# The cross-attentions of a residual megakernel: batch 0 taken ahead of batch 1, and two PSUM copies moved from VectorE to ScalarE

## The chip, the cores and the metric

The kernel runs on 1 core of one Trainium2 chip. The metric is device time in microseconds. The kernel before takes 590.37 us, the median of 3 runs (589.95 to 591.42).

## The reference

x is [2, 512, 128] in fp32: 2 batches (b0 and b1), 512 tokens, 128 channels. Eight sublayers are added to it, each on the layernorm of x (the last has norms of its own):

```python
x = x + xcond0(norm(x), ctx)      # cross-attention, 16 heads of 8, 77 keys
x = x + bitlinear_ffn(norm(x))
x = x + mono_attention(ctx, norm(x))
x = x + fp4_ffn(norm(x))
x = x + xcond2(norm(x), ctx)      # cross-attention
x = x + moe_ffn(norm(x))          # 8 experts, 2 used
x = x + xcond3(norm(x), ctx)      # cross-attention
x = x + local_attention_net(norm(x))   # 2 layers, each with a gelu net

def xcond(query, ctx):            # the three cross-attentions
    q, k, v = heads(query @ Wq.T + bq), heads(ctx @ Wk.T + bk), heads(ctx @ Wv.T + bv)
    s = (q @ k.T * tau + delta) / sqrt(8)
    return merge(softmax(s) @ v) @ Wo.T + bo
```

## The kernel before, in words

The program is one list of 11 stages, k = 0 to 10, and each engine runs its own part of every stage in order, written out by hand; semaphores are the only coupling, and each engine takes its instructions strictly in the order of the code. Stages 0, 4 and 6 are the cross-attentions (`x_pe`, `x_act`, `x_dve`), stage 1 the bitlinear net, 2 the mono attention, 3 the fp4 net, 5 the experts, 7 to 10 the local network. Both batches' x stay in SBUF; work is in tiles of 128 tokens, four to a batch. PSUM has 8 banks of 128x512, four in the program's `bank[0]` and four in `bank[1]`.

*The norm.* `ln_stats` (VectorE: 4 BATCH_NORM_STATS2 at L350, 4 BATCH_NORM_AGGREGATE at L357, veps at L359), then GpSimd's power at L393 gives rstd, then `ln_apply` (VectorE, 4 TENSOR_SCALAR at L377 for each batch). It is done by the stage before: in stage 3 and in stage 5 (`moe_dve`, last loop) VectorE adds b0 to x, measures b0, adds b1, measures b1 and then applies b0 and b1, by `ln_between`.

*The front of a cross-attention.* The PE turns the four normed tiles of a batch (L409) into `bank[b][3]`; ScalarE copies them (L422). Then come the queries: a batch's heads are laid out in two slots (three heads in each of four groups, and one in each of four), so two matmuls (L555) write `bank[b][0]` and `bank[b][1]`; ScalarE adds the bias of slot 0 (L723), VectorE that of slot 1 (L764). For each of b0's four tiles the PE then makes the scores (L563, 16 weight loads with 32 rows each), into all four banks of `bank[t % 2]`: tile 0 and 2 use `bank[0]`, tile 1 and 3 `bank[1]`, which must be free of b1's turned norm and queries. VectorE takes the row maxima (L770, 128x1232). In stages 4 and 6 the PE begins with 4 filler matmuls (`keep_busy`, L399) and turns and queries both batches before the first scores; in stage 0 b0's queries stand ahead of b1's turn.

*The middle.* The maxima are turned (L590) and added to the queries as one more row (L776), the scores are made again with keys on the partitions in 12 pieces (L603), and ScalarE takes their exponentials (L742) into SBUF. The values (L613) sum 12 pieces into two banks per batch, `O_BANK`: pieces 0 to 7 slot 0, pieces 8 to 11 slot 1.

*The back.* Each slot of a batch is copied to SBUF (b0 by VectorE, L780; b1 by ScalarE, L746 to L749), turned (`turn_out`, L621), divided by its sums by VectorE (reciprocal L785, product L789), turned back (`turn_back`, L627), copied to SBUF again (b0 by VectorE in `keep_back`, L797; b1 by ScalarE, L757) and projected (L641). VectorE adds the result to x (L802). In stages 0 and 4 ScalarE also loads the table of the next stage's silu (L752). Behind the first addition VectorE does the norm of the next stage.

*Queues beside them.* SyncE issues the late weights (L2090) when both batches have left stage 5, and GpSimd prepares the third attention's keys and values (L498, L509) in stage 4, behind that stage's two rstd.

Of the kernel before, what the change touches and what calls it, by code (L numbers as in the profile page):

```python
# [12 lines left out]
B, S, D = 2, 512, 128  # L13
# [43 lines left out]
def build(nc, A, packed, out):  # L57
    ctx = ExitStack()
    with ctx:
# [319 lines left out]

        def ln_between(dve, k, b):  # L380

            if k >= len(STAGES):
                return
            ln_stats(dve, k, b)
            if b == 1:
                ln_apply(dve, k, 0)
                ln_apply(dve, k, 1)
# [7 lines left out]
        def keep_busy(dst, n):  # L395


            for _ in range(n):
                te.matmul(dst, ones_sq[:, :], ident[:, :].rearrange("p (a c) -> p a c", a=1).to_broadcast([P, 4, P]),  # L399
                          start=True, stop=True)  # L400
# [141 lines left out]
        def columns_of(b, s, part):  # L542
            ts = tiles_of(b, s, part)
            return slice(ts[0] * P, (ts[-1] + 1) * P)

        def x_pe(pe, k):
# [97 lines left out]
                if s:  # L644
                    ins.then_inc(proj_psum[b], 1)

            if k:
                keep_busy(bank[0][0][:, :], 4)
            turn_normed(pe, k, 0, Y[0])
            if k == 0:  # L650
                pe.wait_ge(w_in["query"], W_ALL["query"])
            if k == 0:
                queries(0)
            turn_normed(pe, k, 1, Y[1])
            if k == 0:
                bitw_pe(pe)
            else:
                queries(0)
            queries(1)
            for t in range(NT):  # L660
                scores_first(t)
            turn_max(0, 0)
            if k == 0:
# [29 lines left out]
            turn_out(0, 1)  # L693
            turn_back(0, 0)
            values(1, 4, 5, 6, 7)
            turn_back(0, 1)
            values(1, 8, 9, 10, 11)
            turn_out(1, 0)
            turn_out(1, 1)
            project(0, 0)  # L700
            project(0, 1)
            turn_back(1, 0)
            project(1, 0)
            for part in range(2):
                turn_back(1, 1, part)
# [12 lines left out]
        def x_act(act, k):  # L718
            i = XC[k]

            def query(b, s):
                act.wait_ge(q_psum[b], SLOTS * i + s + 1)
                sc.activation(qT[b][:, s, :], bank[b][s][:, :], ACT.Identity,  # L723
                              bias=W["a_bq"][:, i, s:s + 1]).then_inc(q_sb[b], 1)

            yT_act(act, k, 0)
            if k == 0:
                query(0, 0)
            yT_act(act, k, 1)
            if k:  # L730
                query(0, 0)
            query(1, 0)
            if k == 0:
                values_act(act, 0)
            for b in range(B):
                for n, (s, g, c0, c1) in enumerate(PIECES):
                    act.wait_ge(s_psum[b], NP * i + n + 1)
                    if i == 1 and n == 7:

                        act.wait_ge(kblk_ready[b], NX)  # L740
                        act.wait_ge(vblk_ready[b], NX)
                    sc.activation(PT[b][n][0:c1 - c0, :], bank[0][n % RING][0:c1 - c0, :], ACT.Exp).then_inc(p_sb[b], 1)  # L742
            if k == 0:
                gauss_act(act)
            act.wait_ge(o_psum[1], SLOTS * i + 1)
            sc.activation(oS[1][:, 0, :], O_BANK[1][0][:, :], ACT.Copy).then_inc(xo_sb[1], 1)  # L746
            act.wait_ge(o_psum[1], SLOTS * (i + 1))
            sc.activation(oS[1][:, 1, 0:2 * P], O_BANK[1][1][:, 0:2 * P], ACT.Copy).then_inc(xo_sb[1], 1)
            sc.activation(oS[1][:, 1, 2 * P:S], O_BANK[1][1][:, 2 * P:S], ACT.Copy).then_inc(xo_sb[1], 1)  # L749
            if k != 6:  # L750

                sc.activation(table[:, :], zeros[:, :], ACT.Silu)  # L752
            for s in range(SLOTS):
                for part in range(PARTS(1, s)):
                    act.wait_ge(back_psum[1], N_XN[1] * i + s + part + 1)
                    cols = columns_of(1, s, part)
                    sc.activation(oS[1][:, s, cols], T_BANK[1][s][part][:, cols], ACT.Copy).then_inc(back_sb[1], 1)  # L757

        def x_dve(dve, k):
            i = XC[k]  # L760
# [31 lines left out]
                                    .rearrange("p (n a) -> p n a", a=1).to_broadcast([P, n, DK]),  # L792
                                    ALU.mult).then_inc(xn_sb[b], 1)

            def keep_back(b, s):
                dve.wait_ge(back_psum[b], N_XN[b] * i + s + 1)
                v.tensor_copy(oS[b][:, s, :], O_BANK[b][s][:, :]).then_inc(back_sb[b], 1)  # L797

            def add(b, part):
                dve.wait_ge(proj_psum[b], PARTS(b, 1) * i + part + 1)  # L800
                ts = tiles_of(b, 1, part)
# [7 lines left out]
            if k == 0:  # L809
                bitw_scale(dve)  # L810
                fp4w_scale(dve, 0)
            bias(1, 1)
            for t in range(NT):
                maxima(0, t, range(GS))
                if t == NT - 1:
                    add_max(0, 0)
# [13 lines left out]
            normalise(0, 1)  # L830
            if k == 0:
                fp4w_scale(dve, 2)
            keep_back(0, 0)
            keep_back(0, 1)
            normalise(1, 0)
            normalise(1, 1)
            add(0, 0).then_inc(x_done[0], 1)
# [459 lines left out]
        def fp4_dve(dve, k):  # L1297
# [29 lines left out]
            scale(1, 1)  # L1327
            add(0)
            fp4_round(dve, 1, 2)
            ln_between(dve, k + 1, 0)  # L1330
            add(1)
            ln_between(dve, k + 1, 1)

        HQ = NT + 1

# [195 lines left out]
        def moe_dve(dve, k):  # L1531
# [41 lines left out]
            for e in range(E_N):  # L1573
                for f in range(EC):
# [18 lines left out]
                                                      bank[b][3][:, :].rearrange("p (t d) -> p t d", d=D), ALU.add))  # L1593
                    if e:
                        add(e - 1, f)
            for b in range(B):
                add(E_N - 1, b)
                ln_between(dve, k + 1, b)

# [720 lines left out]
```

## Time and profile before

| what | value |
|---|---|
| median of 3 runs | 590.37 us (589.95 to 591.42) |
| the profiled execution's own time | 588.28 us |
| its span, first to last instruction | 586.5 us |
| mean granted TensorE clock | 0.965 of full |
| PE busy | 521.4 us (89%) |
| VectorE (DVE) busy | 384.5 us (66%) |
| ScalarE (ACT) busy | 261.7 us (45%) |
| GpSimd (POOL) busy | 130.3 us (22%) |

The profiled execution is one run, 2.09 us under the median; its span leaves out 1.8 us around the first and the last instruction. PE is the matmul stream, PEld the weight loads beside it. Busy shares are over the whole span, through stages with different limits, and filler matmuls count as busy, so the share of an engine doesn't say what a stage waits for; the timelines do. In a timeline row the first number is the start, the second the time from the first start to the last end of so many merged instructions, and what stands in brackets is the idle time before it and who ended it. The clock is given as a share of 2.4 GHz.

### The profile page before, as it was taken

Reading aid. Unit: us, or ns where it says so; the run is one execution under the profiler, and the core shown is the slowest. Engines: PE = TensorE matmul, PEld = TensorE weight load, DVE = VectorE, ACT = ScalarE, POOL = GpSimd, SP = SyncE. Lnnn points to the kernel's source line nnn. Section 1 sums busy time; section 2 is a strip of 40 time slices with the busy share of each in tenths; the row PEclk is TensorE's granted clock in tenths of the full one; section 3 lists DMA queues with packets and bytes.
Section 4 is the critical chain, followed back from the end, with each engine's and each line's share of the span. In section 5 each row is a group of like instructions: output and inputs, shape, how many; then the busy total and the mean of one; then the engine's idle time right before and its main releaser. Section 6 shows DMA issues by size and latency. Waiting matters only on the chain. (4 is left out here: it accounts for less than half of the span.)

```text
span 586.5 us, 9743 instructions
## 1 busy us (share of the span) xinstructions
PE 521.4 (89%) x3848; PEld 340.4 (58%) x3849; DVE 384.5 (66%) x889; ACT 261.7 (45%) x574; POOL 130.3 (22%) x153
## 2 busy tenths in 40 slices
PE   4899879967899999999989799978899799988897
PEld 3555357635455466666664456567765366667754
DVE  5877986998766845544695699735453599544452
ACT  2165665423265322222245455456742544466641
POOL 4731113100200000000150177810010287500010
PEclk9999798778999999999999999989999999989999
DMA  8500000000000000000420000500000000500000
GB/s 303 201 2 1 1 2 0 0 1 1 1 1 2 0 1 2 0 1 0 181 89 1 0 1 1 129 1 2 2 2 0 0 2 17 113 1 3 2 1 36
DMA packets 6087, 16.14 MB, mean 28 GB/s; under 512 B 2144, under 2 KB 3177, under 8 KB 5274
## 3 DMA queue, kind: packets, MB, share of 16 engines
q1 hardware_dynamic: 6042, 15.52, 8.4%
q8 instruction: 30, 0.49, 0.3%
q14 instruction: 15, 0.12, 0.1%
HBM read 11.27 MB, written 0.52 MB: 20 GB/s over the span
## 5 line engine op out<-in xcount | busy, mean ns | idle before, releaser
L393 POOL TENSOR_TENSOR rstd<-veps,neg_half 128x4 f32<-128x4 f32 x20 | 21.2, 1060 | 331.7 <-DVE veps L359 331.7
L1633 POOL TENSOR_TENSOR rotAbuf<-qnbuf,wdT_buf 128x512 f32<-128x512 f32 x32 | 47.7, 1512 | 40.6 <-issue 29.2
L1667 PE MATMUL bank<-late_buf,yT 128*128 128x512 f32 x96 | 44.7, 600 | 7.4 <-ACT yT L1806 4.4
L1521 ACT ACTIVATE big<-bank,w_mb 128x512 f32<-128x512 f32 x32 | 22.0, 687 | 59.5 <-PE bank L1461 59.5
L1581 DVE SCALAR_TENSOR_TENSOR big<-bank,w_mb,big 128x512 f32<-128x512 f32 x32 | 24.0, 750 | 31.4 <-ACT big L1521 31.4
L1944 DVE TENSOR_TENSOR rotBbuf<-qnbuf,wtmp 128x512 f32<-128x512 f32 x32 | 39.2, 1264 | 0.1
L1873 ACT ACTIVATE prT<-bank,mx 128x128 f32<-128x128 f32 x128 | 34.5, 394 | 9.7 <-DVE mx L1960 9.7
L770 DVE TENSOR_REDUCE qnbuf<-bank 128x8 f32<-128x616 f32 (+1 forms) x36 | 35.4, 1011 | 3.8 <-PE bank L563 3.0
L1960 DVE TENSOR_REDUCE mx<-bank 128x4 f32<-128x512 f32 x32 | 20.6, 686 | 22.9 <-PE bank L1732 22.8
L1498 PEld LDWEIGHTS bank<-late_buf,big 128*128 128x128 f32 x256 | 30.6, 192 | 6.6 <-issue 6.5
L1460 PE MATMUL bank<-yT,late_buf 128*128 128x512 f32 x64 | 33.1, 599 | 0.0
L1461 PE MATMUL bank<-yT,late_buf 128*128 128x512 f32 x64 | 32.7, 592 | 0.0
L1667 PEld LDWEIGHTS bank<-late_buf,yT 128*128 128x128 f32 x96 | 16.8, 189 | 25.7 <-issue 13.6
L1498 PE MATMUL bank<-late_buf,big 128*128 128x128 f32 x256 | 31.0, 276 | 0.5 <-ACT qbuf L1529 0.5
L603 PE MATMUL bank<-qbuf,Kg 32*128 32x512 f32 (+2 forms) x144 | 31.0, 637 | 0.5 <-DVE qbuf L776 0.5
L399 PE MATMUL bank<-w_keys,ones_sq 128*128 128x512 f32 x60 | 30.9, 646 | 0.0
L563 PEld LDWEIGHTS bank<-Kg,qbuf 32*128 32x128 f32 x384 | 23.3, 190 | 8.6 <-DVE qnbuf L770 3.6
L563 PE MATMUL bank<-Kg,qbuf 32*128 32x77 f32 (+1 forms) x384 | 27.3, 332 | 0.2
L1854 ACT ACTIVATE qbuf<-bank 128x512 f32<-128x512 f32 x16 | 9.6, 597 | 39.1 <-PE bank L1695 39.1
L1777 PE MATMUL bank<-big,sS 128*64 128x65 f32 x512 | 21.6, 238 | 4.9 <-ACT sS L1882 4.9
L1691 PEld LDWEIGHTS bank<-w_keys,rotAbuf 128*128 128x128 f32 x128 | 15.8, 191 | 16.0 <-POOL rotAbuf L1633 12.8
L1917 DVE TENSOR_REDUCE ss<-prT 128x16 f32<-128x1024 f32 x16 | 19.4, 1210 | 8.2 <-ACT prT L1815 8.2
(306 smaller groups left out, 1151.0 us busy)
## 6 DMA issues: line engine op xcount, KB each, us to landing
late_buf<-in_mL SPq DMA_DIRECT2D x3, 1024.0 KB
big<-big SPq DMA_DIRECT2D x4, 520.0 KB, 5.7
big<-big SPq DMA_DIRECT2D x4, 390.0 KB, 3.8
late_buf<-in_lLqkv SPq DMA_DIRECT2D x1, 1536.0 KB, 6.5
w_keys<-in_keys SPq DMA_DIRECT2D x1, 979.5 KB
w_query<-in_query SPq DMA_DIRECT2D x1, 768.0 KB, 6.9
late_buf<-in_lLw SPq DMA_DIRECT2D x1, 682.0 KB, 8.6
X<-in_x SPq DMA_DIRECT2D x2, 256.0 KB, 5.0
```

The source lines that it names most:

```text
L399: te.matmul(dst, ones_sq[:, :], ident[:, :].rearrange("p (a c) -> p a c", a=1).to_broadcast([P, 4, P]), start=True, stop=True)
L563: ins = te.matmul(to[g][:, c0:c1], qT[b][rows, s, t * P:(t + 1) * P], Kg[i][b][rows, c0:c1], start=True, stop=True)
L603: te.matmul(bank[0][n % RING][0:c1 - c0, :], Kg[i][b][rows, c0:c1], qT[b][rows, s, :], start=True, stop=True).then_inc(s_psum[b], 1)
L770: v.tensor_reduce(Mx[b][:, t, groups[0]:groups[-1] + 1, R_MAX:R_MAX + GS], banks[t % 2 if b == 0 else 1][:, groups[0]:groups[-1] + 1, 0:GK ...
L1460: te.matmul(bank[b][0][:, :], W["mL1"][:, e, f * P:(f + 1) * P], yT[b][:, :], start=True, stop=True)
L1461: te.matmul(bank[b][1][:, :], W["mL2"][:, e, f * P:(f + 1) * P], yT[b][:, :], start=True, stop=True)\
L1498: ins = te.matmul(bank[b][2][:, t * P:(t + 1) * P], big[b][:, at:at + P], W["mL3"][:, e, f, :], start=(f == 0), stop=(f == EC - 1))
L1581: v.scalar_tensor_tensor(out=big[b][:, at:at + S], in0=bank[b][1][:, :], scalar=W["mb2"][:, e, f:f + 1], in1=big2[b][:, (2 + c % 2) * S:(3 ...
L1633: gp.tensor_tensor(rotA[b][:, a, :, :], qn[b][:, a, :, :], tabC[:, t, a:a + 1, :].to_broadcast([P, LH, LD]), ALU.mult)\
L1667: ins = te.matmul(bank[b][j][:, :], yT[b][:, t * P:(t + 1) * P], W["lLqkv"][:, l, j * LHD:(j + 1) * LHD], start=True, stop=True)
L1873: ins = sc.activation(Pn[b][f][:, c * P:(c + 1) * P], bank[b][f][:, c * P:(c + 1) * P], ACT.Exp, bias=mx[b][:, at:at + 1])
L1944: ins = v.tensor_tensor(rotB[b][:, :, :, h * H2:(h + 1) * H2], qn[b][:, :, :, (1 - h) * H2:(2 - h) * H2], tabS[:, t, :, h * H2:(h + 1) * H ...
```

## The change

Seven edits, all in the cross-attentions and the norms ahead of them:
1. Stages 3 and 5, VectorE: b0's norm is applied ahead of b1's statistics (in stage 5 also behind b1's last addition, in stage 3 ahead of b1's addition). `ln_between` remains for stage 1, its guard is gone.
2. Stages 4 and 6, VectorE: b1's norm is applied in `x_dve`, behind the bias of b0's slot 1; the first maximum of b0 stands behind it, ahead of the bias of b1.
3. Stages 4 and 6, PE: b0 is turned, queried and its tile 0 scored before b1 is turned; tiles 1 to 3 follow b1's queries.
4. Filler matmuls: none in stage 4 (4 before), 2 in stage 6 (4 before).
5. Stages 4 and 6, ScalarE: the bias of b0's slot 0 ahead of the copy of b1's turned norm.
6. All three, PE: the values of pieces 8 to 11 of b1 and its first turn out stand ahead of b0's second turn back; b1's first turn back stands between b0's two projections.
7. All three: `keep_back` of b0 is ScalarE's, one slot ahead of b1's keep-out of slot 1 and one behind it, ahead of the table load.

```diff
--- before.py
+++ after.py
@@ -379,8 +379,6 @@
 
         def ln_between(dve, k, b):
 
-            if k >= len(STAGES):
-                return
             ln_stats(dve, k, b)
             if b == 1:
                 ln_apply(dve, k, 0)
@@ -644,20 +642,19 @@
                 if s:
                     ins.then_inc(proj_psum[b], 1)
 
-            if k:
-                keep_busy(bank[0][0][:, :], 4)
+            if k == 6:
+                keep_busy(bank[0][0][:, :], 2)
             turn_normed(pe, k, 0, Y[0])
             if k == 0:
                 pe.wait_ge(w_in["query"], W_ALL["query"])
-            if k == 0:
-                queries(0)
+            queries(0)
+            if k:
+                scores_first(0)
             turn_normed(pe, k, 1, Y[1])
             if k == 0:
                 bitw_pe(pe)
-            else:
-                queries(0)
             queries(1)
-            for t in range(NT):
+            for t in range(1 if k else 0, NT):
                 scores_first(t)
             turn_max(0, 0)
             if k == 0:
@@ -693,13 +690,13 @@
             turn_out(0, 1)
             turn_back(0, 0)
             values(1, 4, 5, 6, 7)
-            turn_back(0, 1)
             values(1, 8, 9, 10, 11)
             turn_out(1, 0)
+            turn_back(0, 1)
             turn_out(1, 1)
             project(0, 0)
+            turn_back(1, 0)
             project(0, 1)
-            turn_back(1, 0)
             project(1, 0)
             for part in range(2):
                 turn_back(1, 1, part)
@@ -724,11 +721,8 @@
                               bias=W["a_bq"][:, i, s:s + 1]).then_inc(q_sb[b], 1)
 
             yT_act(act, k, 0)
-            if k == 0:
-                query(0, 0)
+            query(0, 0)
             yT_act(act, k, 1)
-            if k:
-                query(0, 0)
             query(1, 0)
             if k == 0:
                 values_act(act, 0)
@@ -742,19 +736,27 @@
                     sc.activation(PT[b][n][0:c1 - c0, :], bank[0][n % RING][0:c1 - c0, :], ACT.Exp).then_inc(p_sb[b], 1)
             if k == 0:
                 gauss_act(act)
-            act.wait_ge(o_psum[1], SLOTS * i + 1)
-            sc.activation(oS[1][:, 0, :], O_BANK[1][0][:, :], ACT.Copy).then_inc(xo_sb[1], 1)
-            act.wait_ge(o_psum[1], SLOTS * (i + 1))
-            sc.activation(oS[1][:, 1, 0:2 * P], O_BANK[1][1][:, 0:2 * P], ACT.Copy).then_inc(xo_sb[1], 1)
-            sc.activation(oS[1][:, 1, 2 * P:S], O_BANK[1][1][:, 2 * P:S], ACT.Copy).then_inc(xo_sb[1], 1)
+            def keep_out(s, cols):
+                act.wait_ge(o_psum[1], SLOTS * i + s + 1)
+                sc.activation(oS[1][:, s, cols], O_BANK[1][s][:, cols], ACT.Copy).then_inc(xo_sb[1], 1)
+
+            def keep_back(b, s, part=0):
+                act.wait_ge(back_psum[b], N_XN[b] * i + s + part + 1)
+                cols = columns_of(b, s, part)
+                sc.activation(oS[b][:, s, cols], T_BANK[b][s][part][:, cols], ACT.Copy).then_inc(back_sb[b], 1)
+
+            keep_out(0, slice(0, S))
+            keep_back(0, 0)
+            keep_out(1, slice(0, 2 * P))
+            keep_out(1, slice(2 * P, S))
+            keep_back(0, 1)
             if k != 6:
 
                 sc.activation(table[:, :], zeros[:, :], ACT.Silu)
             for s in range(SLOTS):
                 for part in range(PARTS(1, s)):
-                    act.wait_ge(back_psum[1], N_XN[1] * i + s + part + 1)
-                    cols = columns_of(1, s, part)
-                    sc.activation(oS[1][:, s, cols], T_BANK[1][s][part][:, cols], ACT.Copy).then_inc(back_sb[1], 1)
+                    keep_back(1, s, part)
+
 
         def x_dve(dve, k):
             i = XC[k]
@@ -792,10 +794,6 @@
                                     .rearrange("p (n a) -> p n a", a=1).to_broadcast([P, n, DK]),
                                     ALU.mult).then_inc(xn_sb[b], 1)
 
-            def keep_back(b, s):
-                dve.wait_ge(back_psum[b], N_XN[b] * i + s + 1)
-                v.tensor_copy(oS[b][:, s, :], O_BANK[b][s][:, :]).then_inc(back_sb[b], 1)
-
             def add(b, part):
                 dve.wait_ge(proj_psum[b], PARTS(b, 1) * i + part + 1)
                 ts = tiles_of(b, 1, part)
@@ -809,8 +807,11 @@
             if k == 0:
                 bitw_scale(dve)
                 fp4w_scale(dve, 0)
+            else:
+                ln_apply(dve, k, 1)
+                maxima(0, 0, range(GS))
             bias(1, 1)
-            for t in range(NT):
+            for t in range(1 if k else 0, NT):
                 maxima(0, t, range(GS))
                 if t == NT - 1:
                     add_max(0, 0)
@@ -830,8 +831,6 @@
             normalise(0, 1)
             if k == 0:
                 fp4w_scale(dve, 2)
-            keep_back(0, 0)
-            keep_back(0, 1)
             normalise(1, 0)
             normalise(1, 1)
             add(0, 0).then_inc(x_done[0], 1)
@@ -1327,9 +1326,10 @@
             scale(1, 1)
             add(0)
             fp4_round(dve, 1, 2)
-            ln_between(dve, k + 1, 0)
+            ln_stats(dve, k + 1, 0)
+            ln_apply(dve, k + 1, 0)
             add(1)
-            ln_between(dve, k + 1, 1)
+            ln_stats(dve, k + 1, 1)
 
         HQ = NT + 1
 
@@ -1593,9 +1593,11 @@
                                                       bank[b][3][:, :].rearrange("p (t d) -> p t d", d=D), ALU.add))
                     if e:
                         add(e - 1, f)
-            for b in range(B):
-                add(E_N - 1, b)
-                ln_between(dve, k + 1, b)
+            add(E_N - 1, 0)
+            ln_stats(dve, k + 1, 0)
+            add(E_N - 1, 1)
+            ln_apply(dve, k + 1, 0)
+            ln_stats(dve, k + 1, 1)
```

## Rows read from the trace of the kernel before

**Rows 1.** VectorE's timeline in the front of stage 6: start us, us, engine, line, operation:

```profile
283.96 1.13 DVE L1568 SCALAR_TENSOR_TENSOR X<-bank,comb,X 128x128 f32<-128x128 f32 x4
...
286.53 2.35 DVE L377 TENSOR_SCALAR Y<-X,mv,rstd 128x128 f32<-128x128 f32 x8
...
291.03 0.75 DVE L764 TENSOR_SCALAR qbuf<-bank,w_keys 128x512 f32<-128x512 f32 x1 [2.15 <-PE bank L555]
...
293.56 5.63 DVE L770 TENSOR_REDUCE qnbuf<-bank 128x16 f32<-128x1232 f32 x4
```

**Rows 2.** The other engines' timeline in the front of stage 6:

```profile
284.13 1.01 POOL L393 TENSOR_TENSOR rstd<-veps,neg_half 128x4 f32<-128x4 f32 x1 [91.05 <-DVE veps L359]
...
288.06 0.60 ACT L422 ACTIVATE yT<-bank 128x512 f32<-128x512 f32 x1 [9.54 <-PE bank L409]
...
289.10 3.61 PE L555 MATMUL bank<-yT,w_query 128*128 128x512 f32 x8
...
295.48 0.85 PE L563 MATMUL bank<-Kg,qbuf 32*128 32x231 f32 x16
```

**Rows 3.** Front of stage 4; last, two windows: PE, PEld, DVE, ACT, POOL, clock:

```profile
143.72 1.01 POOL L393 TENSOR_TENSOR rstd<-veps,neg_half 128x4 f32<-128x4 f32 x1 [34.47 <-DVE veps L359]
...
145.50 0.69 DVE L1309 TENSOR_TENSOR X<-X,bank 128x512 f32<-128x512 f32 x1 [1.86 <-PE bank L1385]
...
147.62 2.99 DVE L377 TENSOR_SCALAR Y<-X,mv,rstd 128x128 f32<-128x128 f32 x8
...
155.36 5.62 DVE L770 TENSOR_REDUCE qnbuf<-bank 128x16 f32<-128x1232 f32 x4
...
144.00:147.00 3.00, 3.00 (x10) 1.98 (x10) 1.47 (x5) 0.00 (x0) 0.72 (x1) 0.51 0.01 3
...
155.30:161.00 5.70, 3.83 (x54) 2.91 (x54) 5.59 (x6) 0.38 (x1) 0.00 (x0) 1.00 0.00 0
```

**Rows 4.** The timeline in the back of stage 6, all engines:

```profile
310.68 2.06 ACT L742 ACTIVATE prT<-bank 128x512 f32<-128x512 f32 x4 [2.05 <-PE bank L603]
...
317.97 0.60 ACT L742 ACTIVATE kbuf<-bank 77x512 f32<-77x512 f32 x1
...
318.73 0.42 PEld L627 LDWEIGHTS bank<-w_keys,on 128*128 128x128 f32 x4 [0.85 <-DVE on L789]
...
318.86 0.60 ACT L746 ACTIVATE qbuf<-bank 128x512 f32<-128x512 f32 x1 [0.29 <-PE bank L613]
...
319.32 0.62 PE L613 MATMUL bank<-rotAbuf,Vc 77*32 77x512 f32 x1
...
320.45 0.38 ACT L748 ACTIVATE qbuf<-bank 128x256 f32<-128x256 f32 x1 [1.00 <-PE bank L613]
...
321.16 0.42 PEld L621 LDWEIGHTS bank<-w_keys,qbuf 128*128 128x128 f32 x4 [0.43 <-ACT qbuf L749]
...
321.55 1.86 PEld L641 LDWEIGHTS bank<-w_query,qbuf 128*128 128x128 f32 x16
...
323.34 0.47 PEld L627 LDWEIGHTS bank<-w_keys,qnbuf 128*128 128x128 f32 x4
...
323.65 0.69 DVE L802 TENSOR_TENSOR X<-X,bank 128x512 f32<-128x512 f32 x1
...
324.08 0.60 ACT L757 ACTIVATE qbuf<-bank 128x512 f32<-128x512 f32 x1 [2.97 <-PE bank L627]
...
326.89 0.42 DVE L802 TENSOR_TENSOR X<-X,bank 128x256 f32<-128x256 f32 x1 [1.03 <-PE bank L641]
```

**Rows 5.** ScalarE's table load in the back of stage 4:

```profile
182.94 1.28 ACT L752 ACT_TABLE_LOAD   x1
...
184.23 0.20 ACT L752 ACTIVATE table<-zeros 128x1 f32<-128x1 f32 x1
```

**Rows 6.** B0's queries and their bias in the front of stage 0:

```profile
12.67 3.75 PE L555 MATMUL bank<-yT,w_query 128*128 128x512 f32 x4 [0.73 <-issue]
...
16.54 0.75 DVE L764 TENSOR_SCALAR qbuf<-bank,w_keys 128x512 f32<-128x512 f32 x1 [1.59 <-PE bank L555]
```

## The prediction, made before the changed kernel was run

> **What bounds the kernel now.** I read the page first, then the timelines around the two places that the diff touches, then the granted clock there. No engine is full all the time: the kernel is a chain of stages, and what counts is which wait ends last at each seam. Times below are microseconds of the profiled execution, whose span is 586.5. Call b0 and b1 the two batches, the *front* of a cross-attention the way from the norm to the last row maximum of b0, and the *back* the way from the last exponentials of b1 to the additions to x. There are three cross-attentions: the first (stage 0), the second (stage 4) and the third (stage 6). The front changes in stages 4 and 6, the back in all three.
>
> *Front, stage 6* [rows 1, 2]. VectorE (DVE) adds and measures b0, adds and measures b1, and only then applies both norms, from 286.53. The PE turns both, ScalarE (ACT) copies, the PE makes the queries from 289.10, and VectorE's four maxima run without a gap from 293.56 to 299.19. The reader should see that the rstd of b0 was there at 285.14 (284.13 + 1.01), 1.4 before it was used, and that VectorE is mostly idle from 288.9 to 292.7. *Front, stage 4* [rows 3]: here the idle time is larger. The rstd of b0 is there at 144.73, the addition of b1 has to wait for the PE until 145.50, and the applications start at 147.62.
>
> *Back* [rows 4]. The last exponential of b1 ends at 318.57, but the PE first turns back slot 1 of b0 (318.73), so the last values start at 319.32. The PE then projects both slots of b0 in one piece (from 321.55) although b1's normalised slot waits to be turned back at 323.34; behind that stand ScalarE's copy (324.08), the projections of b1 and VectorE's addition at 326.89.
>
> **Back, step by step** (stage 6; the same order repeats at the same distances in the other two).
> 1. The last four values no longer stand behind the turn back: they start when the last exponential has landed, at 318.65 instead of 319.32.
> 2. ScalarE's copy of slot 1 starts 1.13 behind them (319.32 to 320.45), so 319.78 would do. ScalarE now also has the copy of b0's slot 0 ahead of it: its copy of b1's slot 0 at 318.86 and then that one, each 0.49 behind the other (four exponentials take 2.06, one 0.60), which gives 319.84. So 0.61 of the 0.67 is kept: turn out of slot 1 at 320.55, not 321.16.
> 3. Behind it comes one projection instead of two: 8 of the 16 weight loads, 0.93 of 1.86. Turn back of b1's slot 0 starts at 320.55 + 0.42 + 0.93 = 321.9, not 323.34. ScalarE's copy follows 0.74 later, at 322.64, not 324.08.
> 4. The other projection of b0 runs behind that turn, from 322.35 to 323.3, and VectorE's addition of b0 starts at about 323.5, against 323.65. It gains almost nothing.
> 5. VectorE needs 0.69 for that addition [rows 4] and 1.5 for the statistics behind it (from the end of an addition, 285.09, to the applications, 286.53, and the link) [rows 1], so it comes to b1's first addition at 323.5 + 2.2 = 325.7. The PE has that half ready by about 325.55. Before it was 326.89. From here on VectorE's order is unchanged, and its stretch sets the next stage's start: **1.15 gained per stage**.
>
> The two copies that VectorE loses earn nothing by themselves: it was waiting around them. On ScalarE they cost 0.60 each, hidden in the wait for turned tiles. The bounds: at least the 0.61 of step 2, at most the 1.44 of step 3. I take 1.15, since step 5 names the engine that is last. Three stages: 3.45 (1.8 to 4.3).
>
> In stages 0 and 4 ScalarE also loads a table, and this load now stands between b0's last copy and b1's first. The row shows 1.28 for the load and the next activation 0.01 behind it, ending at 184.43 [rows 5]. b0's last copy ends, on stage 6's scale, at about 321.3, so the load and its dummy are over at 322.8: 0.15 after b1's copy could start, which step 5 still hides. The Trainium skill (ScalarE: Activation LUTs, What ACT_TABLE_LOAD costs) adds a drain and says some 2.66 for a switch of table sets. By that page the copy would start 1.5 late in two stages and most of their gain would be gone: the sum would come to about 589.0, not 587.0. The row has no drain, so I go by the row.
>
> **Front, stage 6.** b0's applications start at 285.24, 1.29 earlier, and take half of 2.35, to 286.36. VectorE then measures b1 (1.44, from 285.09 to 286.53) to 287.8. ScalarE's turned copy is 1.53 behind the start of the applications (286.53 to 288.06): 286.77. It lasts 0.60, the queries start at 287.42, and VectorE's bias is 1.93 behind them (289.10 to 291.03): 289.35 to 290.10. VectorE stands idle for 1.5 ahead of it, and **b1's applications are queued behind this bias**, although their rstd is there at 288.9. So they run from 290.10 to 291.2. The scores of b0 take 0.85, the first maximum runs from 291.25 to 292.65, 2.3 earlier than before. But b1's own chain only begins now: turned copy at 291.66, queries at 292.31, bias at 294.24 to 294.99, and the scores of the second tile, which use b1's banks, land at 296.0. VectorE idles 1.6 in between. The other three maxima take 3 x 1.41, to 300.2, against 299.19: **1.0 lost**. In other words b0's first maximum is early, but the second tile's needs both batches, and the batches now go one behind the other.
>
> **Front, stage 4.** From the start of the applications to the last maximum the new order takes 15.0 (285.24 to 300.2). The start is at 144.83 instead of 147.62. The addition of b1 slides from 145.50 to 145.95, which its slack carries. 144.83 + 15.0 = 159.8, and 0.15 more for transposes at the lower clock that stands there (0.51 of full from 144 to 147) [rows 3]. Before it ended at 160.98: **1.05 gained**. GpSimd's work on the third attention's keys is queued behind b1's rstd and comes 0.45 later; nobody needs it until stage 6. Both fronts together: zero.
>
> The filler matmuls that go (four in stage 4, two of four in stage 6) were not on the path: the transposes wait for VectorE. If their cover is gone it shows in the clock, below. SyncE's queue: the late weights are issued when b1's last expert is added, and this addition (283.96) keeps its place, with nothing new queued on SyncE, so neither queue nor transfer moves; stage 7 is the first to use them, a whole attention later. The removed guard in the helper costs nothing: every call that remains has a next stage.
>
> **Sum.** -3.45 + 1.0 - 1.05 = -3.5, taken as -3.4. The profiled execution took 588.28, 2.1 under the median of the three runs, 590.37. By its own time the change gives 584.9; against the median, 587.0.
>
> **Rivals.**
> - *Part of a front at the lower clock.* The PE is now idle four times for about 1 in each new front, where it was filled. The trace shows the clock at 0.51 from 144 to 147 although the PE is busy throughout [rows 3], so a thin stretch ahead can cost the next. Stage 0 shows what it costs: queries from 12.67 to the bias at 16.54 are 3.87 instead of 1.93 [rows 6]. One such pair in one front: +1.9, **588.9**. Against it: the thin stretch of the maxima from 155.3 to 161 (PE records 3.83 of 5.70, much of it matmuls on 32 rows) kept the full clock [rows 3]. Chance 0.22.
> - *Slower.* The same mechanism over whole fronts: both pairs of queries in each of the two stages at 1.2 GHz, 4 x 1.94, and about 0.3 of transposes per stage, 8.4 in all: **595.4**. The kernel is slower from the point where more than 3.4 of it arrives, that is, two of the four pairs. Chance 0.12.
> - *The back gives half.* If ScalarE, with copies of both batches and the table load, is last instead of VectorE, stages 0 and 4 give 0.15 (step 4's) each instead of 1.15: **589.0**. The row of the load speaks against it [rows 5]. Chance 0.08. The Trainium skill's figure for the table load would lead here.
> - *A low stretch goes away.* Everything behind stage 0 starts 1.15 earlier, and the half-clock stretch at 144 may not come: 3 us at half speed, half of it given back, **585.5**. Chance 0.10.
>
> **Numbers.** The forecast case has 0.48 and gives 587.0. A measurement of this kernel can tell about 0.3%, 1.8 us, from no change: faster means under 588.6, slower above 592.1. Faster is the forecast and the vanished stretch, 0.58; within 0.3% are the partly lost clock and the half back, 0.30; slower 0.12. The range takes in all but the slower case and the lowest bound: 585.2 to 590.6.
>
> **What would show it.** Right: the last values start within 0.1 of the last exponential; b1's first turn back stands about 1.4 earlier in each back; VectorE goes from b0's statistics into b1's addition without a wait; the first maximum of stages 4 and 6 is early and followed by a VectorE gap of some 1.6; from the first application to the last maximum it takes about 15 in both. Wrong: that distance under 14 or above 16, a granted clock under 1 between the first application and the fourth maximum, ScalarE's copy of b1 starting right behind the table load, or a back that gives under 0.6.

## The result, and the profile after

The changed kernel takes **596.23 us**, the median of 4 runs (596.12 to 601.24), against 590.46 (589.95 to 591.42) for 4 runs of the one before: ratio 1.0117 [1.0063, 1.0171]. It is slower, where faster was forecast. Measured again in a later session the ratio was 1.0103 [1.0053, 1.0153]. A ratio compares runs within 1.5% of the fastest of their kernel, a median takes all; where that makes a difference it is said.

The execution profiled took 596.33 us. From its page:

```profile
span 594.5 us, 9719 instructions
...
PE 525.2 (88%) x3836; PEld 343.0 (58%) x3837; DVE 379.4 (64%) x883; ACT 264.7 (45%) x580; POOL 130.4 (22%) x153
...
PEclk9999887977689999999869999979999999989999
```

VectorE lost the two copies (384.5 to 379.4), ScalarE got them (261.7 to 264.7). Nothing grew by the 8.0 that the span grew; what moved is the granted clock, a mean of 0.943 where it was 0.965.

The back, stage 6, all engines (start, us, engine, line, operation):

```profile
325.20 0.60 ACT L736 ACTIVATE kbuf<-bank 77x512 f32<-77x512 f32 x1
...
325.84 0.59 PE L611 MATMUL bank<-rotAbuf,Vc 77*32 77x512 f32 x1
...
327.06 0.67 ACT L741 ACTIVATE qbuf<-bank 128x256 f32<-128x256 f32 x2
...
327.78 0.42 PEld L619 LDWEIGHTS bank<-w_keys,qbuf 128*128 128x128 f32 x4
...
328.17 0.97 PEld L639 LDWEIGHTS bank<-w_query,qbuf 128*128 128x128 f32 x8
...
329.06 0.47 PEld L625 LDWEIGHTS bank<-w_keys,qnbuf 128*128 128x128 f32 x4
...
330.70 0.69 DVE L800 TENSOR_TENSOR X<-X,bank 128x512 f32<-128x512 f32 x1 [0.64 <-PE bank L639]
...
332.82 0.41 DVE L800 TENSOR_TENSOR X<-X,bank 128x256 f32<-128x256 f32 x1
```

These answer to [rows 4]: the last values start 0.04 behind the last exponential (325.80), one projection of 0.97 instead of two stands ahead of b1's turn back (329.06), and VectorE goes from b0's statistics into b1's addition with no wait: 2.12 between the two additions, 3.24 before. The back works as forecast.

The front does not. VectorE in stage 4, and two of the PE's rows:

```profile
140.63 0.68 DVE L1308 TENSOR_TENSOR X<-X,bank 128x512 f32<-128x512 f32 x1
...
141.93 3.71 PE L553 MATMUL bank<-yT,w_query 128*128 128x512 f32 x4 [0.69 <-ACT yT L420]
145.68 0.75 DVE L766 TENSOR_SCALAR qbuf<-bank,w_keys 128x512 f32<-128x512 f32 x1 [2.85 <-PE bank L553]
146.34 1.11 DVE L377 TENSOR_SCALAR Y<-X,mv,rstd 128x128 f32<-128x128 f32 x4
147.48 1.44 DVE L772 TENSOR_REDUCE qnbuf<-bank 128x16 f32<-128x1232 f32 x1
148.70 3.67 PE L553 MATMUL bank<-yT,w_query 128*128 128x512 f32 x4 [0.69 <-ACT yT L420]
152.41 0.75 DVE L766 TENSOR_SCALAR qbuf<-bank,w_keys 128x512 f32<-128x512 f32 x1 [3.49 <-PE bank L553]
```

Both pairs of queries take 3.7, where a pair takes 1.98 at clock 1.00 (stage 6, from 294.59). The granted clock over them is 0.53 and 0.54, so they run at 1.2 GHz nearly throughout. The pair in stage 0 [rows 6] is as long, but the trace of the kernel before gives 1.00 for it (12.67 to 16.42): those rows show the length and not the clock. By stretches, in windows (PE, PEld, DVE, ACT, POOL busy; clock; DMA): in stage 4 from b0's first application to its last maximum, then to b1's last maximum, and the same in stage 6. First the kernel before, then after:

```profile
147.62:160.99 13.37, 11.51 (x91) 6.65 (x89) 9.94 (x16) 3.85 (x5) 3.33 (x7) 1.00 0.00 1
160.99:169.30 8.31, 8.26 (x90) 6.00 (x90) 7.42 (x10) 5.08 (x10) 0.00 (x0) 1.00 0.01 2
286.53:299.19 12.66, 10.31 (x87) 6.09 (x86) 9.31 (x16) 3.85 (x5) 1.76 (x4) 1.00 0.77 298
299.19:307.49 8.30, 8.25 (x90) 6.00 (x90) 7.42 (x10) 5.07 (x10) 7.02 (x13) 1.00 0.01 2
```

```profile
139.60:159.35 19.75, 15.35 (x89) 7.98 (x87) 11.32 (x25) 3.85 (x5) 3.30 (x7) 0.67 0.00 1
159.35:171.36 12.01, 11.95 (x90) 8.40 (x90) 7.51 (x11) 5.11 (x10) 0.00 (x0) 0.58 0.01 1
286.07:302.62 16.55, 11.56 (x86) 6.25 (x86) 10.64 (x24) 3.85 (x5) 5.32 (x13) 0.89 0.62 237
302.62:314.66 12.04, 11.99 (x90) 8.41 (x90) 7.49 (x10) 5.13 (x10) 3.45 (x4) 0.58 0.01 2
```

Two things are to be seen. The fronts run at 0.67 and 0.89 of the clock. And the stretch behind each, in which nothing was edited and the PE is busy for 11.95 of 12.01, runs at 0.58 too: 12.0 instead of 8.3.

Two cautions belong here. In stage 4 the clock was low (0.51 from 138.60 to 139.60) before b0's application at 139.60, the first edited instruction of that front. So the front's edits did not begin that stretch; their part is in what came behind it. And these rows are of one execution: another one of the same kernel, shown under *Once more*, has the low clock in other places.

**Where the 8.0 comes from**, by VectorE's additions in the two traces. At b1's addition ahead of stage 4 the new kernel is 4.9 ahead (140.63 against 145.50 [rows 3]): one back, 1.3, and less of the low clock before it (some 23 us of it up to there, for 33, read off in windows of one microsecond). At b0's addition at the end of stage 4 (187.42 against 185.45) it is 2.0 behind, at that of stage 6 (330.70 against 323.65) 7.05, at b1's there 5.9, and at the end 8.0; most of the last 2 is low clock again (394 to 402 and 524 to 528, before 389 to 393 and 515 to 519).

### The profile page after: what moved, and what is told of

The parts are those of the page before. It is cut to its first block and busy times, and to the rows that moved or that the text cites. A ratio compares the mean times of both kernels' runs of the same rounds, so it can differ in the third digit from the quotient of the medians.

```text
span 594.5 us, 9719 instructions
## 1 busy us (share of the span) xinstructions
PE 525.2 (88%) x3836; PEld 343.0 (58%) x3837; DVE 379.4 (64%) x883; ACT 264.7 (45%) x580; POOL 130.4 (22%) x153
## 5 line engine op out<-in xcount | busy, mean ns | idle before, releaser
L561 PEld LDWEIGHTS bank<-Kg,qbuf 32*128 32x128 f32 x384 | 27.2, 229 | 17.9 <-issue 7.5
L601 PE MATMUL bank<-qbuf,Kg 32*128 32x512 f32 (+2 forms) x144 | 36.3, 726 | 0.7 <-DVE qbuf L778 0.7
L561 PE MATMUL bank<-Kg,qbuf 32*128 32x77 f32 (+1 forms) x384 | 31.5, 386 | 3.6 <-DVE qbuf L766 3.6
L397 PE MATMUL bank<-w_keys,ones_sq 128*128 128x512 f32 x48 | 24.6, 639 | 0.5 <-DVE big L904 0.5
L736 ACT ACTIVATE prT<-bank 128x512 f32<-128x512 f32 x24 | 12.4, 602 | 27.6 <-PE bank L601 27.6
```

Source lines behind the costliest of these rows:

```text
L561: ins = te.matmul(to[g][:, c0:c1], qT[b][rows, s, t * P:(t + 1) * P], Kg[i][b][rows, c0:c1], start=True, stop=True)
L601: te.matmul(bank[0][n % RING][0:c1 - c0, :], Kg[i][b][rows, c0:c1], qT[b][rows, s, :], start=True, stop=True).then_inc(s_psum[b], 1)
```

## The experiments

Call *front* the edits 1 to 5 and *back* the edits 6 and 7. All kernels compute the same; a filler is a matmul into a bank that is free.

**The halves.** e1_back_only is the kernel before with edits 6 and 7, e2_front_only with 1 to 5.

> The back's edits alone (values ahead of turns back, ScalarE copies b0's returns, split projections); fronts and fillers as before. Theory A (the back gives 1.1 in each attention, the front loses the clock): 587.0, that is 3.4 under before, and b0's addition to b1's first addition takes 2.1 instead of 3.24 in all three. Rival B (the back gives nothing outside its own stage, because stages behind it shift against the clock): within 1 of before.

> The fronts' edits alone (norm of b0 applied early, b0 scored ahead of b1's norm, fillers cut); backs as before. Theory A: slower than before by 7 to 10 (598 to 600), with the granted clock under 0.75 in the fronts of stages 4 and 6 and on through the maxima. Rival C (the loss lies in the back's ScalarE copies): within 2 of before.

e1: 584.81 (582.65 to 586.50, 6 runs), **0.9921 [0.9892, 0.9949]**. e2: 595.22 (590.17 to 601.53, 10), 1.0082 [1.0047, 1.0117]. The slowdown is the fronts'. Two things that were expected of e2 did not come. It lies 5.5 over the kernel before by the medians and 4.8 by the ratio, not 7 to 10. And its profiled execution, one of its faster ones (592.87), has no clock under 0.75: the fronts take 16.69 at 0.90 and 15.27 at 1.00, the stretches behind them 8.30 at 1.00 and 9.66 at 0.82. The back alone gives 4.7 by the ratio, and 3.9 by rows: from b1's last maximum to b1's first addition it takes 18.09 for 19.39, 1.30 less in each of three stages. e1 has the lowest median of the study and beats both kernels.

**Is it the order or the clock?** e3_after_filled is the changed kernel with fillers where its PE stands idle. Then it was asked where they are needed: e4 has only the old four at the head.

```diff
@@ x_pe, e3 against after
-            if k == 6:
+            if k:
                 keep_busy(bank[0][0][:, :], 2)
             turn_normed(pe, k, 0, Y[0])
+            if k:
+                keep_busy(bank[1][0][:, :], 1)
...
             if k:
+                keep_busy(bank[1][0][:, :], 1)
                 scores_first(0)
             turn_normed(pe, k, 1, Y[1])
+            if k:
+                keep_busy(bank[1][2][:, :], 1)
...
             queries(1)
+            if k:
+                keep_busy(bank[1][2][:, :], 1)
@@ e4 against after
-            if k == 6:
-                keep_busy(bank[0][0][:, :], 2)
+            if k:
+                keep_busy(bank[0][0][:, :], 4)
```

> The changed kernel with filler matmuls in the gaps of its fronts: 2 ahead of b0's turn, 1 each behind b0's turn, b0's queries, b1's turn and b1's queries, in stages 4 and 6. Theory A (the clock is the loss): the clock stays at 1.00 through both fronts and the time is 587 to 588. Rival D (the serial order itself is the loss, the clock only goes with it): still above 592, with maxima as late as in the changed kernel.

> The changed kernel with the 4 fillers of before put back at the head of both fronts, nothing in the gaps. Theory A with the gaps as cause: fillers at the head help only partly, 590 to 595, the clock still falls in at least one front. Rival E (the removed head fillers alone are the cause): 587 to 588 and a full clock in both fronts.

e3: 586.84 (11), 0.9964 [0.9939, 0.9990]; one of the eleven took 852.99, the others 583.60 to 589.29. e4: 592.21 (585.57 to 598.29, 12), 1.0024 [0.9993, 1.0055]. Windows of e3, the same four stretches:

```profile
140.00:157.41 17.41, 15.90 (x101) 8.46 (x99) 11.33 (x25) 3.85 (x5) 3.30 (x7) 0.93 0.00 1
157.41:165.71 8.30, 8.25 (x90) 6.01 (x90) 7.42 (x10) 5.08 (x10) 0.00 (x0) 1.00 0.01 2
280.33:295.59 15.26, 13.35 (x94) 7.23 (x94) 10.65 (x24) 3.85 (x5) 2.92 (x7) 1.00 0.69 257
295.59:305.30 9.71, 9.66 (x90) 6.70 (x90) 7.41 (x10) 5.08 (x10) 5.83 (x10) 0.82 0.01 3
```

Ten matmuls that compute nothing, six more in stage 4 and four more in stage 6, give back 9.4 by the medians (596.23 less 586.84), 9.0 or 8.2 by the ratios (1.0117 or 1.0103 less 0.9964). They leave the order as it is and only add work, so 8 to 9 of the loss is clock. The clock of 1.00 that was expected in both fronts came in stage 6 alone. What is left against e1, 2.0 (586.84 less 584.81), is the order and what the fillers don't mend, as the 0.93 of the first row and the 0.82 of the last. In e4, with four fillers at each head, the fronts take 18.98 at 0.91 and 17.21 at 0.90, and the stretches behind them 8.3 at 1.00. So the head is not the place, and for two reasons. The clock falls all the same, and in stage 4 the fillers are in the way: they run from 142.22 to 145.82, b0's application begins at 142.55, and ScalarE's turned copy comes 3.74 behind it. In the changed kernel's second profile, with no fillers there, it is 1.54 behind. Some 2.2 of the 18.98 is the fillers' own time.

**What the order costs at full clock.** In e3's stage 6 the clock is 1.00 and VectorE shows the forecast chain:

```profile
280.33 1.11 DVE L377 TENSOR_SCALAR Y<-X,mv,rstd 128x128 f32<-128x128 f32 x4
...
284.54 0.75 DVE L773 TENSOR_SCALAR qbuf<-bank,w_keys 128x512 f32<-128x512 f32 x1 [1.70 <-PE bank L553]
285.20 1.11 DVE L377 TENSOR_SCALAR Y<-X,mv,rstd 128x128 f32<-128x128 f32 x4
286.34 1.44 DVE L779 TENSOR_REDUCE qnbuf<-bank 128x16 f32<-128x1232 f32 x1
289.58 0.75 DVE L773 TENSOR_SCALAR qbuf<-bank,w_keys 128x512 f32<-128x512 f32 x1 [1.80 <-PE bank L553]
291.31 4.28 DVE L779 TENSOR_REDUCE qnbuf<-bank 128x16 f32<-128x1232 f32 x3 [0.97 <-PE bank L561]
```

e5_filled_b1_first puts b1's application ahead of the bias that it was queued behind.

```diff
@@ x_dve, e5 against e3
+            else:
+                ln_apply(dve, k, 1)
             bias(0, 1)
...
             else:
-                ln_apply(dve, k, 1)
                 maxima(0, 0, range(GS))
```

> e3_after_filled with the application of b1's norm ahead of the bias of b0's slot 1, as soon as its rstd is there. If what costs the new front its time at full clock is b1's application queued behind that bias, the way from the first application to the end of the maxima in stage 6 goes from 15.3 to about 14.2, and the kernel gains 2 on e3_after_filled. If the chain turn, query, score of b1 itself is what costs, it stays within 0.4 of 15.3.

589.12 (12), 1.0006 [0.9977, 1.0036]: no gain, and the front of stage 6 takes 15.71 for 15.26, at clock 1.00 in both. Its VectorE rows there:

```profile
281.77 1.11 DVE L377 TENSOR_SCALAR Y<-X,mv,rstd 128x128 f32<-128x128 f32 x4
...
285.41 1.11 DVE L377 TENSOR_SCALAR Y<-X,mv,rstd 128x128 f32<-128x128 f32 x4 [1.12 <-POOL rstd L391]
286.44 0.74 DVE L773 TENSOR_SCALAR qbuf<-bank,w_keys 128x512 f32<-128x512 f32 x1
288.24 1.44 DVE L779 TENSOR_REDUCE qnbuf<-bank 128x16 f32<-128x1232 f32 x1 [1.06 <-PE bank L561]
291.48 0.75 DVE L773 TENSOR_SCALAR qbuf<-bank,w_keys 128x512 f32<-128x512 f32 x1 [1.79 <-PE bank L553]
```

b1's norm is ready earlier and b1's bias comes *later*: 9.71 behind the first application, 9.25 in e3. The PE's order holds b1: its turn stands behind the scores of b0's tile 0, these wait for b0's bias, and the bias now waits for b1's application. My reading of the queue behind the bias was true and not the limit.

**One stage each.** On top of e1: e7 has the new front in stage 4 alone (no fillers there), e12 the same with 2 fillers at the head and one in each of four gaps, e8 the new front in stage 6 alone with its 2.

```diff
@@ e7 against e1 (e8: the same for k == 6, and the end of stage 5)
-            if k == 0:
+            if k in (0, 4):
                 queries(0)
+            if k == 4:
+                scores_first(0)
...
-            ln_between(dve, k + 1, 0)
+            ln_stats(dve, k + 1, 0)
+            ln_apply(dve, k + 1, 0)
             add(1)
-            ln_between(dve, k + 1, 1)
+            ln_stats(dve, k + 1, 1)
```

> The back's edits in all three attentions, the new front in stage 4 alone (no fillers there). Theory A (each new front costs its clock, then the maxima and second scores run at the lower clock until the exponentials): 588 to 592, with the clock low from the front to the end of b1's maxima in stage 4 and full in stage 6's front. By my prediction's own sum for stage 4 (1.05 gained): 583.7.

> The back's edits in all three, the new front in stage 6 alone (2 fillers at its head). Theory A: 587 to 591, clock low somewhere between the front and the end of b1's maxima in stage 6. By my prediction's own sum for stage 6 (1.0 lost): 585.8.

```diff
@@ x_pe, e12 against e7
+            if k == 4:
+                keep_busy(bank[0][0][:, :], 2)
             turn_normed(pe, k, 0, Y[0])
+            if k == 4:
+                keep_busy(bank[1][0][:, :], 1)
...
             if k == 4:
+                keep_busy(bank[1][0][:, :], 1)
                 scores_first(0)
             turn_normed(pe, k, 1, Y[1])
+            if k == 4:
+                keep_busy(bank[1][2][:, :], 1)
...
             queries(1)
+            if k == 4:
+                keep_busy(bank[1][2][:, :], 1)
```

> e7_front_stage4_only with fillers in stage 4's front: 2 at its head and 1 in each of four gaps. If the 8.7 by which that kernel stands over e1_back_only is the clock, nearly all of it goes: 584 to 587, and the way from the front to the end of b1's maxima runs at full clock. If it is the order of the work, the time stays above 590.

e7: 593.54 (584.67 to 595.16, 12); its ratio, 1.0020 [0.9979, 1.0062], leaves out the upper half of its own spread, so the median says more here. Its profiled execution is one of the upper half, 594.83. e8: 586.46 (580.33 to 594.00, 12), 0.9938 [0.9901, 0.9975]. e12: 587.28 (582.32 to 590.62, 12), 0.9973 [0.9941, 1.0006]. Stage 4's front without fillers costs 8.7 over e1, and six fillers bring 6.3 of it back, which is clock; by the ratios these are 5.8 and 2.8. e8 is a miss for Theory A: in the execution profiled its front takes 15.26 and the stretch behind it 8.30, both at 1.00, and the time is near the 585.8 of my prediction's own sum. So the new front of stage 6 can keep the full clock without fillers in its gaps. Windows of e7 (front of stage 4, stretch behind it, and the stretch behind the *unedited* front of stage 6), then e12's front and the stretch behind it:

```profile
143.63:163.71 20.08, 15.28 (x86) 8.18 (x86) 11.46 (x25) 3.85 (x5) 3.30 (x7) 0.66 0.00 1
163.71:173.31 9.60, 9.54 (x90) 6.75 (x90) 7.51 (x11) 5.10 (x10) 0.00 (x0) 0.83 0.01 2
301.91:313.88 11.97, 11.92 (x90) 8.07 (x90) 7.43 (x10) 5.24 (x10) 6.89 (x13) 0.57 0.01 2
```

```profile
141.29:157.09 15.80, 14.29 (x98) 7.58 (x96) 11.47 (x25) 3.85 (x5) 3.30 (x7) 1.00 0.00 1
157.09:166.81 9.72, 9.66 (x90) 6.70 (x90) 7.42 (x11) 5.08 (x10) 0.00 (x0) 0.82 0.01 2
```

The third row of e7 matters: a low stretch can turn up in a stage whose front is the old one, with its four fillers at the head, and behind a front at 1.00. e10, below, has one there too (9.63 at 0.82). The last row of e12 is a miss: full clock was expected up to the end of b1's maxima.

**Fillers in the old order, and fillers late.** e6 is e1 without `keep_busy` ahead of the fronts. e11 is the changed kernel with two fillers where the maxima have thinned the PE, behind `turn_max(0, 0)`.

```diff
@@ e6 against e1
-            if k:
-                keep_busy(bank[0][0][:, :], 4)
@@ e11 against after
             turn_max(0, 0)
+            if k:
+                keep_busy(bank[0][2][:, :], 2)
```

> e1_back_only (old fronts) without any filler at the head of the fronts in stages 4 and 6. If the fillers that were cut are what held the clock, it falls here too, in stage 4 above all, and the time is 588 or more. If the old order's own work is dense enough, it stays within 1 of e1_back_only's 584.8.

> The changed kernel with 2 filler matmuls behind the first turn of b0's maxima, where the PE waits for VectorE, in stages 4 and 6. If the second scores run slowly because the thin stretch of the maxima cannot lift a clock that fell in the front, the way from b0's last maximum to b1's last goes back from 12.0 to 8.3 to 10 in at least one stage, and the time is 589 to 594. If something else stretches it, it stays at 12.

e6: 587.94 (586.85 to 594.33, 12), 1.0013 [0.9973, 1.0052], against e1's 0.9921: the four fillers ahead of each old front are worth 3.1 by the medians and 5.4 by the ratios. Its fronts, in windows:

```profile
145.54:161.15 15.61, 13.05 (x86) 7.24 (x86) 9.94 (x16) 3.85 (x5) 3.33 (x7) 0.78 0.01 1
285.41:299.03 13.62, 11.37 (x86) 6.68 (x86) 9.30 (x16) 3.85 (x5) 3.71 (x10) 0.87 0.70 277
```

They take 15.61 and 13.62 where e1 takes 13.30 and 12.67; the stretches behind them take 8.30 and 8.31, at 1.00. A front at a low clock does not always take the next stretch with it. e11: 593.91 (12), 1.0047 [1.0010, 1.0085]: between after and e3, so a late filler gives back a part at most. Its stretches take 9.48 and 8.93, within what was expected, but the changed kernel has 8.30 and 9.63 in its second profile, so this can't be credited to the fillers.

**The back, taken apart.** e9 has edit 6 alone, e10 edit 7 alone.

```diff
@@ e9 against the kernel before (e10: e1 with these lines put back)
-            turn_back(0, 1)
             values(1, 8, 9, 10, 11)
             turn_out(1, 0)
+            turn_back(0, 1)
...
             project(0, 0)
+            turn_back(1, 0)
             project(0, 1)
-            turn_back(1, 0)
```

> The kernel before with the PE's new order in the back alone (values ahead of the second turn back, projections split); VectorE still copies what comes back of b0. Most of the 1.12 per attention should be here, since steps 1, 3 and 4 are moves on the PE: b0's to b1's addition 2.1 to 2.5, time 586 to 587. If VectorE's two copies are what held b1 up, the distance stays above 2.9.

> The kernel before with ScalarE's copies of what comes back of b0 alone, the PE's order as before. VectorE was waiting around these copies, so b0's to b1's addition stays at 3.24 in all three and the time within 1 of before. If the copies were what held b1 up, the distance is near 2.1.

e9: 586.68 (12), 0.9960 [0.9927, 0.9994]. e10: 590.07 (12), 1.0021 [0.9995, 1.0047]. The distance of the additions came as expected, 2.12 in e9 and 3.24 in e10, but it misleads: in e9 b0's addition itself comes 0.60 later. By rows the whole back is 0.51 shorter in e9 (18.88 for 19.39) and 0 to 0.15 in e10, and 1.30 with both. VectorE of e9, stage 6, shows why:

```profile
320.28 0.69 DVE L797 COPY qbuf<-bank 128x512 f32<-128x512 f32 x1 [1.45 <-PE bank L627]
320.88 0.55 DVE L785 RECIPROCAL xrec<-bank 128x64 f32<-128x64 f32 x1
...
323.80 0.69 DVE L802 TENSOR_TENSOR X<-X,bank 128x512 f32<-128x512 f32 x1 [0.39 <-PE bank L641]
...
325.92 0.41 DVE L802 TENSOR_TENSOR X<-X,bank 128x256 f32<-128x256 f32 x1
```

With b0's second turn back later on the PE, VectorE waits 1.45 for it, and b1's reciprocals are queued behind that copy. On ScalarE the copy has nothing urgent behind it.

**Once more.** The three main kernels in a session of their own.

> The changed kernel, unchanged. If front and back simply add (1.0082 x 0.9921), 590 to 591, near before. If the back's shift makes the fronts worse for the clock, 594 to 598 again, with both ways from b0's to b1's last maximum near 12 in the profile.

> e1_back_only once more, beside the changed kernel: 584 to 586, ratio 0.990 to 0.995, fronts 13.3 and 12.7 at full clock.

> e2_front_only once more: 592 to 597, ratio 1.005 to 1.012, the spread of its runs over 1% and its times in the order of their mean clocks.

after 595.28 (6), 1.0103 [1.0053, 1.0153]; back alone 585.53 (10), 0.9931 [0.9905, 0.9958]; front alone 591.92 (12), 1.0063 [1.0031, 1.0096]. The parts don't add: 0.9931 x 1.0063 is 0.9994. The back alone came as expected, with fronts of 13.30 and 12.66 at 1.00. The changed kernel's time did too, but not its stretches. Its profiled execution (591.83, the fastest of the six), the same four windows as above:

```profile
141.49:158.17 16.68, 11.68 (x86) 6.27 (x86) 11.38 (x25) 3.85 (x5) 3.30 (x7) 0.90 0.00 1
158.17:166.47 8.30, 8.25 (x90) 6.01 (x90) 7.42 (x10) 5.08 (x10) 0.00 (x0) 1.00 0.01 2
281.10:301.14 20.04, 15.23 (x86) 8.18 (x86) 10.64 (x24) 3.85 (x5) 7.39 (x15) 0.66 0.52 196
301.14:310.77 9.63, 9.57 (x90) 6.77 (x90) 7.51 (x11) 5.10 (x10) 1.37 (x2) 0.82 0.01 3
```

Not 12 and 12 behind the fronts but 8.30 and 9.63, and it is now the front of stage 6 that takes 20. The instructions are the same; where the low clock falls changes from one execution to the next. What one profile shows of a stretch is therefore an example of the loss and not its fixed place.

Within each kernel the time goes mostly with the mean clock of the run (front alone has a run of 594.49 at 0.962 among others of 590 to 592). For after again:

```
clock 0.957  0.950  0.947  0.943  0.940  0.937
us    591.83 591.97 593.56 597.00 597.54 600.18
```

8.35 us for 0.020, some 4 us for each 0.01.

## Why the prediction was wrong

**The back: right.** The sum took 1.15 a stage. The additions show 3.24 to 2.12, or 1.12, and over the whole back it is 1.30, since b0's addition comes 0.18 earlier. Step 4 had 0.15 for this; step 5 took 2.2 between the additions, where 2.12 was measured, and its 1.19 (326.89 less 325.7) was put down as 1.15. Three stages: 3.9 against 3.45. That VectorE's two lost copies earn nothing by themselves holds (e10), but the PE's order is worth only 0.51 without them (e9): the other 0.8 needs both, which the working didn't say.

**The table load: right.** Stage 4 of after:

```profile
185.29 1.28 ACT L755 ACT_TABLE_LOAD   x1
...
186.58 0.20 ACT L755 ACTIVATE table<-zeros 128x1 f32<-128x1 f32 x1
186.69 0.58 ACT L746 ACTIVATE qbuf<-bank 128x512 f32<-128x512 f32 x1
```

The copy of b1 does start right behind the load's dummy activation, which the prediction named as a sign of its being wrong. It wasn't one: the copy ends at 187.27, the distance of the additions is 2.12 (187.42 to 189.54) as in stage 6, which has no load. The drain that the Trainium skill adds (ScalarE: Activation LUTs, What ACT_TABLE_LOAD costs) is not in these rows: the activation behind the load starts 0.01 after it, and the copy 0.11 after that.

**The front of stage 6: nearly right.** 15.26 at full clock (e3, e8) against 15.0, and 1.3 lost instead of 1.0. e8 lies 1.65 over e1 by the medians, 1.0 by the ratios.

**The front of stage 4: wrong, by 1.2 to 1.5.** It was to gain 1.05 and loses 0.2 to 0.5 at a clock near full. From b0's addition in stage 3 to its last maximum it took 22.49 before, 21.56 in e1, 22.07 in e12 with its fillers and 21.76 without any, in front alone again (its front at 0.94). Two causes. The baseline held a low stretch (144 to 147 [rows 3]) that was counted as slack: in e1, whose clock is 1.00 there, b1's addition is 6.14 behind b0's (136.92 to 143.06), not 7.01. And in the new order that addition is queued behind b0's application, which waits 1.12 for its rstd: 7.30 behind (e12, 135.02 to 142.32). The front itself takes 15.80 in e12, not 15.15, but part of that is e12's own: its turned copy is 2.03 behind the application, where 1.53 was assumed, because two head fillers stand on the PE in front of that turn. Without them, in front alone again, the front takes 15.49.

**The clock: the step that failed.** "The filler matmuls that go ... were not on the path ... If their cover is gone it shows in the clock" was followed by a sum that gives the clock zero, and by two rivals that price it inside the fronts alone, at 1.94 for a pair of queries (and, in the slower one, 0.3 of transposes per stage). The price of a pair was about right: 3.71 for 1.98. What failed is the zero, and that nothing was priced behind the fronts. In the execution of the result, after pays 4.6 in stage 4's front (19.75 for the 15.15 of the working) and 1.3 in stage 6's (16.55 for 15.26), and then 3.7 in *each* stretch behind a front, 7.4 in all, which no case had: 13.3 together. In the one shown under *Once more* the same four terms are 1.5, 4.8, 0 and 1.3, or 7.6. What spoke against it was one row, the thin maxima that kept the full clock [rows 3]. But ahead of these the PE had been busy without a break, 7.68 of the 7.68 from 147.62 to 155.30 (the window's 11.51 less 3.83), so they said nothing of what follows a front that is thin throughout. The slower rival's 595.4 is near 596.23 and had the right mechanism, but the nearness is in part luck: of its four slow pairs of queries three came (3.71, 3.67 and, in stage 6, 3.28; the last took 1.98), and over half of the 13.3 fell behind the fronts, where it had nothing. Its chance, 0.12, was far too small: a clock that already stood at 0.51 at stage 4's door [rows 3] should have weighed more than the maxima.

**What stays open.** Why front and back together (1.0103) are worse than their product (0.9994), and what decides where a low stretch falls. The fillers show that thin fronts cost clock, in the time of the kernel; they do not show why a given stretch was low. The back shifts all that follows by 1.3 a stage, e7 shows a low stretch in unedited code, and two executions of one kernel differ, so it may be that the moment at which a thin stretch falls decides. No run here moved a stretch in time with its work unchanged, so this is argued and not shown.

## What to carry to other kernels

Before filler work is taken out, or a stage is split so that one batch waits where two overlapped, price the matmul clock not only in the stretch edited but also in the dense one behind it, look at more than one profile of the same kernel before a loss is tied to a place, and ask for the same order with its gaps filled as the fair comparison. Read a slack out of a baseline only at the clock that the changed kernel will have. And a gap on an engine that is not the bound is free to fill with a copy only where the engine's next work doesn't stand behind what that copy waits for.

## What the hardware showed

A dense stretch does not by itself get the full clock back at once: 11.95 busy of 12.01 ran at 0.58 behind a front at 0.67, and 8.25 of 8.30 at 1.00 behind one at 0.93. Nor does a front at full clock keep it for what follows: e3's stage 6 has 1.00, and then 0.82 with the PE busy 9.66 of 9.71. The same kernel shows both: behind a front at 0.67 the dense stretch took 12.01, and in another execution 8.30 behind one at 0.90 and 9.63 behind one at 0.66. Ten filler matmuls that compute nothing made the kernel 8 to 9 shorter. And an unchanged kernel spreads over 1 to 2.4% with its clock: e8's runs went from 580.33 (0.979) to 594.00 (0.954), more than any difference of order in this study.
